# The order of the first weight and x loads in a fused attention and FFN kernel, and its TensorE fillers

**Profiler page.** The page is one execution under the profiler, slowest core; times in us unless marked ns, Lnnn a source line. Parts: engine busy times, 40 slices in busy tenths (PEclk is TensorE's granted clock), DMA queues, the critical chain, the costliest instruction groups (busy, mean ns, idle before and its releaser), DMA issues.

```text
span 1142.5 us, 21504 instructions
## 1 busy us (share of the span) xinstructions
PE 1132.6 (99%) x8645; PEld 952.4 (83%) x8645; DVE 923.4 (81%) x1740; ACT 359.6 (31%) x665; POOL 54.8 (5%) x24
## 2 busy tenths in 40 slices
PE   9899999999999999999999999999999999999998
PEld 7788888888888888888888888878888888888887
DVE  5899878879879879789799799888767777867785
ACT  4333334333333332342433433423222211122210
POOL 0000000000000000000000000010000022221022
PEclk9999999999999999999999999999999999999999
DMA  6514214205115125034034077885549923333312
GB/s 213 190 56 131 102 29 155 77 29 166 66 44 164 53 68 170 23 93 159 10 112 139 22 275 276 316 253 174 184 129 335 349 91 104 99 115 115 97 38 93
DMA packets 99701, 151.81 MB, mean 133 GB/s; under 512 B 7443, under 2 KB 84115, under 8 KB 96915
## 3 DMA queue, kind: packets, MB, share of 16 engines
q1 hardware_dynamic: 98594, 135.76, 36.4%
q10 hardware_dynamic: 1008, 14.68, 3.1%
HBM read 95.88 MB, written 54.54 MB: 132 GB/s over the span
## 4 chain that ended last, share of the span: by engine, by line
PE 92%; DVE 4%; DMA 2%; issue 1%; SPq 1%; ACT 0%; DVEq 0%; ACTq 0%
PE psum L950 44%; PE psum L1028 23%; PE psum L1046 5%; PE psum L933 3%; PE psum L918 2%; PE psum L902 2%; PE psum L1080 2%; PE psum L1062 2%; PE psum L279 2%; DMA y_scratch<-a_ysb 2%; PE psum L962 2%; PE psum L911 1%; PE psum L1064 1%; PE psum L974 1%; PE psum L233 1%
## 5 line engine op out<-in xcount | busy, mean ns | idle before, releaser
L950 PE MATMUL psum<-z,w_hi 128*128 128x512 f32 x1536 | 481.5, 394 | 0.0
L950 PEld LDWEIGHTS psum<-z,w_hi 128*128 128x128 f32 x1536 | 282.6, 188 | 56.8 <-issue 0.4
L950 PE MATMUL psum<-z,w_lo 128*128 128x512 f32 x768 | 300.5, 391 | 0.0
L1028 PE MATMUL psum<-f_wform,f_act_hi 128*128 128x512 f32 (+1 forms) x912 | 279.8, 389 | 1.2 <-DVE f_u L1496 1.1
L1028 PEld LDWEIGHTS psum<-f_wform,f_act_hi 128*128 128x128 f32 x912 | 167.9, 188 | 35.4 <-issue 2.6
L1028 PE MATMUL psum<-f_wform,f_act_lo 128*128 128x512 f32 (+1 forms) x456 | 176.1, 386 | 0.0
L950 PEld LDWEIGHTS psum<-z,w_lo 128*128 128x128 f32 x768 | 144.0, 188 | 30.6
L1028 PEld LDWEIGHTS psum<-f_wform,f_act_lo 128*128 128x128 f32 x456 | 85.6, 188 | 17.6
L877 POOL TENSOR_TENSOR f_xn<-f_x,_bbase 128x1024 f32<-128x1024 f32 x16 | 51.3, 3204 | 1008.1 <-DVE f_x L1522 678.3
L1220 ACT ACTIVATE f_act_hi<-f_act_sum 128x512 fp32r<-128x512 f32 x64 | 40.2, 632 | 119.3 <-DVE f_act_sum L1471 48.2
L1220 ACT ACTIVATE f_act_hi<-f_raw 128x512 fp32r<-128x512 f32 x56 | 33.7, 626 | 102.1 <-DVE f_raw L1554 64.8
(11 more groups left out here) (173 smaller groups left out, 1493.5 us busy)
## 6 DMA issues: line engine op xcount, KB each, us to landing
w_forms<-f_prep_lo SPq DMA_DIRECT2D x16, 896.0 KB, 5.4
f_wform<-w_forms SPq DMA_DIRECT2D x7, 2048.0 KB, 13.3
f_wform<-w_forms ACTq DMA_DIRECT2D x7, 2048.0 KB, 16.3
w_st<-in_wqkvT SPq DMA_DIRECT2D x7, 1536.0 KB, 6.5
w_forms<-f_prep_hi SPq DMA_DIRECT2D x16, 640.0 KB, 6.5
m_x<-in_x SPq DMA_DIRECT2D x16, 512.0 KB, 4.6
y_scratch<-a_ysb SPq DMA_DIRECT2D x32, 256.0 KB, 2.8
f_raw<-y_scratch SPq DMA_DIRECT2D x8, 1024.0 KB, 6.0
```

Source lines behind the costliest of these rows:

```text
L950: mm = pe.matmul(dst, w[:, c, x, :], zs, start=(c == 0 and i == 0), stop=(c == KC - 1 and i == 2))
L1028: mm = pe.matmul((prod_bank[i], bank[0])[part][:, cols], a[:, c, :], wform[i][:, w, c, cols], start=(i < 4 and c == 0 and n == 0), stop=(c ...
```

**Starting point.**

| what | value |
|---|---|
| time, median of 3 runs | 1145.55 us (1144.3 to 1145.67) |
| the profiled execution's own time | 1144.36 us |
| its span | 1142.5 us |
| TensorE busy over the span | 1132.6 us (99%) |
| VectorE busy | 923.4 us (81%) |
| ScalarE busy | 359.6 us (31%) |
| granted TensorE clock, 0 to 62 us | 1.00 |
| first mixing matmul (L279) starts | 15.20 us |
| ten weight loads of five fillers (L233), at 5.78 us | 2.21 us |
| 64 weight loads of the first mixing (L279), at 15.20 us | 7.22 us |
| six matmuls of L950 in the chain, at 37.78 us | 1.39 us |
| DMA rate of the slices of 2 us from 8, 10, 12, 14, 16 and 18 us | 251, 11, 260, 264, 0, 266 GB/s |

**Reference program.**

```python
def reference(x, cond_128, ...):                      # x: (32, 64, 1024) f32
    # conditional 1x1 convolution: one mixed weight and bias for each sample
    h = gelu(cond @ W0 + b0); h = gelu(h @ W1 + b1)
    att = softmax(h @ W2 + b2)                        # (32, 8), the router
    agg_w = einsum('bk,koi->boi', att, weight)        # (32, 64, 64)
    agg_b = att @ bias_k                              # (32, 64), the router's bias
    z = einsum('boi,bih->boh', agg_w, x) + agg_b
    # attention over each sample's 64 rows, 32 heads, RoPE, adapter prefix
    q, k, v = split(z @ w_attn.T)
    x = x + (softmax(causal(q @ k.T)) @ v + adapter) @ w_proj.T
    # grouped convolution with context, then a dense FFN with 8 LoRA experts, top 2
    return x + ffn(conv(x) + ctx)
```

**Patch.** K's weights are issued ahead of x of pair 0, and the first four x tiles follow without a wait between them. After the context and the router's bias are stored, the wide copies of the bias for units 1 to 3 are loaded, then x of pair 4, Q's weights, x of pairs 5 and 6. After ten small constants, x of pair 7 is issued ahead of V's weights. A filler is a matmul of 512 moving columns in fp32r in the place of 128 in fp32.

```diff
-    busy = Space(nc, "m", busy_at).take("busy", [P, P])
+    busy = Space(nc, "m", busy_at).take("busy", [P, 512], F32R)
...
-            Sync.load_x(sp, 0)
             Sync.load_w(sp, K_)
-            Sync.load_x(sp, 1)
+            for i in range(NX):
+                Sync.load_x(sp, i)
             sp.wait_ge(ctx_set, 1)
             sp.dma_start(ctx_dram.rearrange("a (b o) -> (a b) o", o=NC), ctx_bias[:]).then_inc(ctx_out, 16)
             sp.wait_ge(aggb_copied, 1)
             sp.dma_start(aggb_dram.rearrange("a (b o) -> (a b) o", o=NC), aggb_rows[:]).then_inc(aggb_out, 16)
-            for i in range(2, NX):
-                Sync.load_x(sp, i)
             sp.wait_ge(aggb_out, 16)
             for u in range(1, NU):
-                if u == 1:
-                    Sync.load_x(sp, NX)
                 sp.dma_start(aggb[u][:], aggb_dram[:, u * UT:(u + 1) * UT].broadcast_to([P, UT])).then_inc(aggb_in[u], 16)
+            Sync.load_x(sp, NX)
+            Sync.load_w(sp, Q_)
             Sync.load_x(sp, NX + 1)
-            Sync.load_w(sp, Q_)
             Sync.load_x(sp, NX + 2)
...
-                pe.matmul(bank[4][:, 0:P], busy[:], busy[:], start=True, stop=True)
+                pe.matmul(bank[4], busy[:, 0:P], busy[:], start=True, stop=True)
...
-            dve.memset(busy[:], 1.0).then_inc(busy_set, 1)
+            dve.memset(busy[:].bitcast(F32), 1.0).then_inc(busy_set, 1)
...
+            mix_sync.load_x(sp, UP + 3)
             mix_sync.load_w(sp, V_)
-            for i in range(UP + 3, NP):
+            for i in range(UP + 4, NP):
                 mix_sync.load_x(sp, i)
```

**Effect.** The kernel needs nearly the same time, 0.3% less.

| | before | with the change |
|---|---|---|
| time, median of 20 runs each on the same chips | 1144.47 us | 1141.04 us |
| range of the runs | 1142.03 to 1147.07 us | 1140.0 to 1144.84 us |
| ratio | | 0.997, 95% interval 0.9963 to 0.9978 |
| span of the profiled execution | 1142.5 us | 1139.1 us |

The kernel is 3.4 us faster (by the interval 2.5 to 4.2 us), and its range is a little narrower. Lines of the new kernel are numbered 3 lower in the mixing (L276 is L279 of before) and 2 lower from the products on (L948 is L950 of before, the products of z with the weights of K, Q and V).

A forecast was written before the change was run, and what follows sets the result against it. TensorE was taken to set the pace, with holes in the first 40 us and none that matter later. Head 1.0, waits for x 3.2, V's weights -0.2 sum to 4.0 us: 1141.6 us, between 1139.8 and 1143.9 us.

The forecast's parts named there:

- first term: Up to the first mixing matmul: shorter fillers and three other places win 1.0 us (0.7 to 1.4).
- The head: From 5.78 us to the first mixing matmul: 512-column fp32r fillers end earlier than the old ones, winning 1.0 us.
- The waits for x: Pairs 5, 6 and 7: earlier loads remove TensorE's 4.0 us of waits; at most 3.4 us can go, 3.2 counted.
- the order of VectorE's adds: Pairs 5 to 7: it keeps part of the at most 3.4 us that can go, so 3.2 us was counted.
- the holes of the queue: Queue idle around 11 and 17 us: issuing 2.5 MB at once fills them, bringing x of pairs 5 and 6 in time.
- the place of pair 7's load: Ahead of V's weights, with a shorter queue, pair 7's x lands near 31.5 to 32 us instead of 35.5.
- V's weights: After the waits: they come about 1 us later relatively, with pair 8's x now behind them; 0.2 us given back.
- That the gain would stay to the end: After about 40 us TensorE has no holes that matter, so what is won early should stay.
- The other side: TensorE at half pace past 10.6 us: about 6 us lost against 4 won, 1147.5 us; slower by over 0.2%: 0.04.

**Why the prediction was right in its sum and wrong in its first term.**

**The main cause.** The kernel is 3.4 us faster (1144.47 to 1141.04 us) because TensorE no longer waits for x in the first 36 us: it waited 1.06, 0.80 and 2.14 us for pairs 5, 6 and 7, and now waits for none; pair 7 is mixed 3.65 us earlier. With the new order of the loads alone, and the old fillers, the kernel took 1141.01 us, the whole gain. With the new fillers alone it took 1145.59 us against 1144.2, no gain. In the trace after the change VectorE sets the pace from 21.5 to 27.4 us, and TensorE from there on.

**The head, counted at 1.0 us: wrong.** TensorE runs its early matmuls at half pace: the router's bias matmul took 2.00 us in the executions in which that pace lasted longer, and 1.05 us in the others. The prediction took 0.43 us for a 512-column filler at half pace and 0.23 us at full pace, in the place of 0.5 us, so that five would end 0.4 to 0.9 us earlier. Its 1.0 us needed the full pace, though it said that the early rows run at half pace. What failed is this term. Five took 2.43 us, 0.49 us each, like the 0.49 us of a 128-column fp32 filler with its two passes and two weight loads. Also the wider tile took 0.50 us to set instead of 0.18, which the prediction left out, and delayed all of the head by 0.4 us. The eight matmuls that mix the router's weights took 0.4 us less (3.18 instead of 3.58 us), because TensorE's pace doubled earlier in their course; that isn't the fillers' doing, as with the old fillers and the new loads they took 3.08 us. Net: the first mixing matmul of x at 15.24 instead of 15.27 us. The Trainium skill, TensorE: Matmul & The Clock Gate, section "Wait — 56ns, not 53.3ns?", states 426.7 ns start to start for 512 columns with the clock at 1.2 GHz and 215.7 ns at 2.4 GHz. The trace has more in both places: 486 ns for these fillers, in rows whose granted clock reads 1.00, and 231 ns for the 512-column products of K, Q and V (L948) later on. What the prediction had seen rightly is that the fillers held up the head: with three in place of five the next matmul started at 7.81 instead of 8.59 us and the first mixing matmul at 14.27 instead of 15.18 us. In the median time (1140.72 against 1141.04 us, not measured side by side) that is not told from nothing.

**The waits for x, counted at 3.2 us with 3.4 us as the most: right mechanism, slightly too small.** It measured 3.65 us at pair 7. The bound was VectorE's idle time in 22.6 to 38.8 us, 16.20 - 12.78 = 3.42 us, and after the change VectorE is indeed busy for the full 16.20 us. But busy time isn't quite work: instructions of 1.22 us that follow each other directly start 1.14 us apart (21.50 and 22.64 us in the trace after), so closing a gap also saves an overlap of 0.08 us. VectorE had two such gaps, 0.93 and 2.50 us, and its add of pair 7 starts at 34.21 instead of 37.82 us, 3.61 us earlier: 3.43 for the gaps, some 0.16 for the two overlaps, and the rest is the head's. The prediction further took off 0.2 us for the order of VectorE's adds, and that cost nothing.

**Why the waits went.** The prediction named the holes of the queue and the place of pair 7's load. In the traces both count. (It called the queue full from 18 us on; from 20 to 22 us it moved 181 GB/s, and 321 to 365 only from 22 us.) With the new order but V's weights still ahead of pair 7, the kernel took 1141.95 us, 2.1 us below the kernel before, and one wait of 0.48 us was left of 4.0 us; with pair 7 ahead of V and the old order otherwise it took 1143.42 us, 0.8 us below and not certain (0.998 to 1.0001). With the full new order it took 1141.01 us, in runs of another time, and no wait for x was left. So most of the waits went by the earlier issue, and the place of pair 7's load takes the last half microsecond. The Trainium skill, DMA: Bandwidth & Descriptors, section "Queues, rings and completion order", states that each DMA engine consumes the descriptors of a ring in their order. The traces with the old fillers agree: x of pair 7 landed at 32.11 us when it was issued behind V's weights, and ahead of them it was there for the mixing at 31.64 us.

**V's weights, counted at 0.2 us lost because they come later and pair 8's x stands behind them: nothing.** Pair 8's x stood behind them before as well. They are issued at 27.20 instead of 28.02 us, since the constants ahead of them go out earlier, and ScalarE takes them up at 34.15 instead of 35.19 us with no wait for the load.

**That the gain would stay to the end: right.** 3.65 us at pair 7, 3.66 us at 65 us, 3.40 us at the last addition.

**The other side, a longer half pace of TensorE costing 6 us: not brought on by the change, as far as seen, but real, and smaller.** Two of the eight profiled executions had it, one with the new fillers and one with the old. It cost 3.9 us up to the end of the first four pairs (26.5 instead of 22.6 us, with the old fillers). The prediction counted the eight router matmuls as doubled too, but they ran at half pace before as well, 3.58 us against 3.61.

So 1.0 us too much in the head, 0.45 us too little for the waits, 0.2 us too much taken off for V and 0.25 us lost by the end of the trace: 4.0 - 1.0 + 0.45 + 0.2 - 0.25 = 3.4 us. The sum came as near as it did because terms counted too low made up for part of the head. And the forecast of 1141.6 us owes its nearness in part to luck: it started from 1145.55 us, the median of three runs, where twenty gave 1144.47 us, 1.1 us less, and that worked against the 0.6 us by which the gain was too large.

Open stays why the new fillers alone were slower (1.4 us by the medians, 1.0005 to 1.0026 by the interval), while the new fillers on top of the new loads cost nothing (1141.04 against 1141.01 us). The one trace of that kernel shows the granted clock at 0.50 for some 3.4 us behind the wait of 2.11 us for x of pair 7; with the waits gone there would be no such place. But the kernel before kept 1.00 behind a wait of 2.14 us, so this is suggested by one execution and not shown.

**What to carry to other kernels.**

At the start, look at the DMA rate in steps of 2 us beside TensorE's waits: a queue that is idle at 11 and 17 us and late at 25 to 36 us wants its loads issued earlier, before any wait of the issuing engine, and loads whose users come later behind those that are wanted first. The gain is bounded by about the next engine's idle time in that stretch (3.4 us here, where 3.65 were won). Before counting on a shorter filler, take its time at the pace that TensorE has there, and count what it takes to fill its operand.

**What the runs showed of the hardware that was not expected.**

**The early pace of TensorE changes at a moment that the program doesn't set.** In six of eight traces it had doubled by 14.5 us, in two it did so at about 22 us, and each of these two kernels has the same program up to 26 us as one of the six. The granted clock in the rows is 1.00 all along; the pace is seen in the matmuls. Busy time by stretch of 1 us (matmuls with their number, then weight loads with theirs), in the kernel before:

```profile
18.00:19.00 1.00, 1.00 (x12) 1.00 (x11) 0.52 (x1) 0.98 (x2) 0.00 (x0) 1.00 0.63 152
19.00:20.00 1.00, 1.00 (x12) 1.00 (x11) 0.92 (x2) 0.98 (x2) 0.00 (x0) 1.00 0.95 381
```

and in the kernel with pair 7's x ahead of V's weights and nothing else changed:

```profile
18.00:19.00 1.00, 1.00 (x7) 1.00 (x6) 0.00 (x0) 0.97 (x2) 0.00 (x0) 1.00 0.00 0
19.00:20.00 1.00, 1.00 (x7) 1.00 (x7) 0.02 (x1) 0.97 (x2) 0.00 (x0) 1.00 0.00 0
```

From 1.5 to 14 us TensorE was busy for 12.47 of 12.50 us in both, with fillers and router matmuls. The Trainium skill, TensorE: Matmul & The Clock Gate, section "What's actually happening", states that the throttled clock is the default and that activity releases it, at a point that varies from run to run. The traces agree in that the pace rises only after a stretch of work, at moments that lie some 8 us apart; that it is the clock they don't show, since the granted clock in their rows reads 1.00 at either pace. The whole change had 16 of 20 runs between 1140.0 and 1141.5 us and 4 between 1143.1 and 1144.8 us; that these four are executions of the late moment would fit, but they have no trace.

**Waits for x have room for a late moment; without them it is passed on.** With pair 7's x ahead of V's weights and the old order otherwise, a mixing of pairs 0 to 3 that ended 3.9 us late left pair 7 at 35.89 us and the copy of the first unit's V at 68.57 us, where the kernel before, at the early moment and with 4.0 us of waits, has 35.76 and 68.45 us. The kernel before itself was not caught at the late moment. In the new order there are next to no waits to take it up: with pair 7's x behind V's weights, the copy came at 69.80 us in an execution of the late moment, and at 65.03 us in the same order with the old fillers at the early one.
